# Sigmoids written into K itself, and a piece and its transpose loaded as one

**Profile.** The page is one execution under the profiler, slowest core; times in us unless marked ns, Lnnn a source line. Parts: engine busy times, 40 slices in busy tenths (PEclk is TensorE's granted clock), DMA queues, the critical chain, the costliest instruction groups (busy, mean ns, idle before and its releaser), DMA issues.

```text
span 89.4 us, 1320 instructions; the slowest of 8 cores (85.1 to 89.6 us)
## 1 busy us (share of the span) xinstructions
PE 67.0 (75%) x376; PEld 41.4 (46%) x376; DVE 61.7 (69%) x158; ACT 49.2 (55%) x137; POOL 28.7 (32%) x47
## 2 busy tenths in 40 slices
PE   0198769629979708999999879998699999992000
PEld 0164557228444309999554369433375533560000
DVE  4755635869795085789999977879968510698980
ACT  6549889939939823889650259612229652022131
POOL 6600000320093000050706510984955660004550
PEclk9999999985999985569999999999999999999855
DMA  1969999999999999999999999999500000000023
GB/s 41 194 191 269 210 325 355 335 337 327 307 268 326 323 313 319 322 312 289 294 274 230 297 316 283 318 339 366 195 15 0 7 0 0 0 0 4 15 103 117
DMA packets 8214, 19.08 MB, mean 213 GB/s; under 512 B 1040, under 2 KB 2320, under 8 KB 8208
## 3 DMA queue, kind: packets, MB, share of 16 engines
q1 hardware_dynamic: 8208, 19.01, 69.7%
HBM read 18.48 MB, written 0.52 MB: 213 GB/s over the span
## 4 chain that ended last, share of the span: by engine, by line
DMA 39%; PE 30%; DVE 14%; SPq 5%; issue 4%; ACT 2%; POOL 2%; DVEq 0%
DMA L<-lower 39%; PE Y L539 16%; PE BANKS L531 12%; DVE K L403 5%; SPq L257 2%; DVE K L417 2%; DVE sq_sum L467 2%; SPq L261 1%; POOL r L299 1%; PE BANKS L549 1%; DVE stats L459 1%; PE BANKS L525 1%; POOL Z L305 1%; ACT A L369 1%; DVE mean_diff L461 1%
## 5 line engine op out<-in xcount | busy, mean ns | idle before, releaser
L539 PE MATMUL Y<-K,Z 128*64 128x512 f32 (+2 forms) x192 | 30.4, 457 | 0.7 <-POOL Z L305 0.7
L403 DVE TENSOR_TENSOR K<-K,L 128x640 f32<-128x640 f32 (+7 forms) x25 | 22.4, 897 | 12.0 <-DMA L<-lower 12.0
L350 ACT ACTIVATE K<-BANKS 128x512 f32<-128x512 f32 (+3 forms) x37 | 18.8, 520 | 21.6 <-PE BANKS L531 21.4
L299 POOL TENSOR_TENSOR r<-deg_c,minus_half 128x1 f32<-128x1 f32 x16 | 14.5, 909 | 45.7 <-DVE deg_c L427 45.6
L531 PE MATMUL BANKS<-ident,K 128*128 128x128 f32 x120 | 19.0, 312 | 8.4 <-DVE deg_parts L417 8.4
L417 DVE CUSTOM_DVE_ANT_0 K<-K,A 128x640 f32<-128x640 f32 (+7 forms) x25 | 22.1, 885 | 3.6 <-ACT A L347 0.9
L531 PEld LDWEIGHTS BANKS<-ident,K 128*128 128x128 f32 x120 | 15.8, 161 | 11.3 <-issue 5.9
L539 PEld LDWEIGHTS Y<-K,Z 128*64 128x64 f32 x192 | 12.3, 136 | 17.6 <-issue 15.4
L347 ACT ACTIVATE A<-BANKS 128x512 f32<-128x512 f32 (+3 forms) x40 | 17.8, 563 | 1.5 <-PE BANKS L525 1.4
L525 PE MATMUL BANKS<-right,left 128*128 128x512 f32 (+3 forms) x40 | 15.2, 514 | 0.7 <-issue 0.7
L525 PEld LDWEIGHTS BANKS<-right,left 128*128 128x128 f32 x40 | 9.6, 262 | 4.6 <-ACT A L347 2.0
(11 more groups left out here) (37 smaller groups left out, 30.3 us busy)
## 6 DMA issues: line engine op xcount, KB each, us to landing
K<-upper SPq DMA_DIRECT2D x6, 384.0 KB, 9.6
L<-lower SPq DMA_DIRECT2D x6, 384.0 KB, 11.6
K<-upper SPq DMA_DIRECT2D x7, 320.0 KB, 5.7
L<-lower SPq DMA_DIRECT2D x7, 320.0 KB, 6.6
K<-upper SPq DMA_DIRECT2D x5, 448.0 KB, 11.7
L<-lower SPq DMA_DIRECT2D x5, 448.0 KB, 11.8
K<-upper SPq DMA_DIRECT2D x2, 512.0 KB, 9.3
L<-lower SPq DMA_DIRECT2D x2, 512.0 KB, 9.4
```

The lines of the kernel that those rows point to most:

```text
L299: pool.tensor_tensor(r[:, t:t + 1], deg_c[:, t:t + 1], minus_half[:, 0:1], ALU.pow).then_inc(r_made, 1)
L350: act.activation(K[:, j, blocks(a, b)], bank(i)[:, blocks(0, b - a)], ACT.Copy, accum_out=deg_parts[:, j, 2 + g:3 + g]).then_inc(bank_empt ...
L403: dve.tensor_tensor(own, own, L[:, c % NL, 0:P * (j1 - j0)], ALU.add).then_inc(dve_added, 1)
L539: last = pe.matmul(Y[C * h:C * (h + 1), k, 0:n1 - n0, :], Z[:, t, :], columns[:, h, n0:n1, :], start=(t == 0), stop=(t == T - 1))
```

**Timings so far.**

| | before |
|---|---|
| time, median of 3 runs | 92.37 us (92.2 to 94.2) |
| the profiled execution's own time | 91.51 us |
| its span on the core of the page | 89.4 us |
| PE (TensorE matmul) busy | 67.0 us (75%) |
| DVE (VectorE) busy | 61.7 us (69%) |
| ACT (ScalarE) busy | 49.2 us (55%) |
| POOL (GpSimd) busy | 28.7 us (32%) |
| DMA queue's share of 16 engines | 69.7% |
| read from HBM | 18.48 MB |
| chain that ended last | DMA 39%, PE 30%, DVE 14% |

**Reference program.**

```python
Ws = 0.5 * (W + jnp.swapaxes(W, -1, -2))
A = jax.nn.sigmoid(U @ U.T)
K = Ws * A[None, :, :]
deg = jnp.maximum(K.sum(axis=-1), EPS)
d = jax.lax.rsqrt(deg)
K = K * d[:, :, None] * d[:, None, :]
return w_scale * jnp.einsum('bnm,bmc->bnc', K, x)
...
x = _layernorm(x + _L0_gnn_ref(x, adj, L0_gnn_U, L0_gnn_w_scale), axis=-1)
```

**Patch.** The host now lays a piece of the upper half and its transpose side by side, and one transfer brings both into one of seven staging buffers S. VectorE adds the two halves inside the buffer. ScalarE writes the sigmoids into K's own place, and VectorE multiplies them there by the sum in the buffer, so the tensor A is gone. A buffer is free again once its piece is multiplied; before, a buffer of L was free after the add. The cuts are written out: row 0 has two pieces of 8 blocks (before three, of 5, 5 and 6), and there are 30 pieces in all. The order on TensorE and the lag of the degrees behind the pieces on VectorE are other ones. The scratch of the beginning and of the end lies in the last row of K and in S.

```diff
--- before.py
+++ after.py
@@ -8,9 +8,10 @@
 
 P = 128
 
-ROWS_PER_GROUP = (4,4,4,2,1,1)
-
-FIRST_ROW_BLOCKS = 6
+ROWS_PER_GROUP = (4, 4, 4, 2, 1, 1)
+
+
+CUTS = ((8,), (9,), (8,), (10,), (9,), (10,), (11,), (11,), (12,), (12,), (12,), (14,), (14,), (), (15,), ())
 MOST_BLOCKS = 8
 
 
@@ -21,15 +22,15 @@
 
 
 ORDER = """
-u0 u1 l2 u2 s1 l1 u3 l13 s1 l9 p0 s1 l7 p1 l4 s5
-l1 s8 p2 l3 s1 p3 p4 s1 p5 s8 p6 s1 p7 s1 p8 s1
-p9 s5 p10 s3 p11.0 p12.0 p13.0 p14.0 p15.0 p11.1 p12.1 k0 p13.1 p14.1 p15.1 p11.2
-p12.2 k1 p13.2 p14.2 p15.2 k2
+u0 u1 l2 u2 l1 u3 l4 s1 l4 p0 l8 s1 l7 s1 l1 p1
+l3 s4 l1 p2 s3 l1 s3 l1 s1 l1 s2 p3 l2 s1 l2 p4
+p5 l2 s4 p6 s6 p7 p8 s2 p9 s5 p10 p11.0 p12.0 s3 p13.0 p11.1
+p12.1 p11.2 p14.0 p12.2 p13.2 p15.0 p13.1 k0 p14.1 p15.1 p14.2 p15.2 k1 k2
 """
 
 
 
-DEGREE_LAG = (0, 1, 0, 1, 0, 1, 0, 1, 0, 1, 0, 1, 0, 1, 0, 0)
+DEGREE_LAG = (0, 1, 0, 0, 1, 1, 1, 1, 1, 1, 1, 1, 0, 1, 2, 2)
 
 PART_ENDS = (8, 14)
 
@@ -41,13 +42,13 @@
 
     chunks = []
     for t in range(T):
-        n = -(-(T - t) // (FIRST_ROW_BLOCKS if t == 0 else MOST_BLOCKS))
-        cuts = [t + (T - t) * i // n for i in range(n + 1)]
-        chunks += [(t, cuts[i], cuts[i + 1]) for i in range(n)]
+        cuts = (t,) + CUTS[t] + (T,)
+        chunks += [(t, a, b) for a, b in zip(cuts, cuts[1:])]
+    assert all(b - a <= MOST_BLOCKS for _, a, b in chunks)
     return chunks
 
 
-def adjacency_resnorm_kernel(nc, x, upper, lower, U, w_scale, out):
+def adjacency_resnorm_kernel(nc, x, both, U, w_scale, out):
     f32 = mybir.dt.float32
     f32r = mybir.dt.float32r
     ALU = mybir.AluOpType
...
@@ -117,24 +121,12 @@
     def fills_before_degree(t):
         return max([0] + [1 + fill_of("strip", s) for s in STRIPS if s[1] == t])
 
-
-    A_ROWS = 8
-    a_width = P * sum(T - t for t in range(A_ROWS))
-
-    def a_at(t):
-        return P * sum(T - u for u in range(0 if t < A_ROWS else A_ROWS, t))
-
-    def a_freed(t):
-        if t < A_ROWS:
-            return 0
-        end = a_at(t) + P * (T - t)
-        return 1 + max(c for c, (u, _, _) in enumerate(CHUNKS) if u < A_ROWS and a_at(u) < end)
-
     def count_to(items, c):
         return sum(i <= c for i in items)
 
-    NL = 4
-    NPART = 2 + NG
+    NS = 7
+    MOST_PIECES = max(len(cuts) + 1 for cuts in CUTS)
+    NPART = MOST_PIECES + NG
 
 
     SPLITS = ((0, QB), (QB, T))
@@ -148,8 +140,8 @@
             return ctx.enter_context(nc.semaphore(name))
 
         K = sb("K", [P, T, N])
-        A = sb("A", [P, a_width])
-        L = sb("L", [P, NL, MOST_BLOCKS * P])
+
+        S = sb("S", [P, NS, 2 * MOST_BLOCKS * P])
 
         left = sb("left", [P, N], f32r)
         right = sb("right", [P, N], f32r)
@@ -160,12 +152,13 @@
 
 
 
-        M_ROW = 6
-        M = A[:, a_at(M_ROW):a_at(M_ROW) + T * P].rearrange("p (t m) -> p t m", m=P)
-
-        YT = A[:, 0:2 * Q].rearrange("p (n m) -> p n m", m=P)
-        T1 = A[:, 2 * Q:2 * Q + T * C].rearrange("p (t c) -> p t c", c=C)
-        H = A[:, 2 * Q + T * C:2 * Q + 2 * T * C].rearrange("p (t c) -> p t c", c=C)
+        M_ROW = T - 1
+        M = K[:, M_ROW, :].rearrange("p (t m) -> p t m", m=P)
+
+
+        YT = S[:, 0, 0:T * C].rearrange("p (n m) -> p n m", m=P)
+        T1 = S[:, 1, 0:T * C].rearrange("p (t c) -> p t c", c=C)
+        H = S[:, 2, 0:T * C].rearrange("p (t c) -> p t c", c=C)
 
         ident = sb("ident", [P, P])
 
@@ -254,12 +247,10 @@
             def load_chunk(c):
                 t, j0, j1 = CHUNKS[c]
                 w = P * (j1 - j0)
-                sp.dma_start(K[:, t, blocks(j0, j1)],
-                             upper[flat_at[c]:flat_at[c + 1]].rearrange("(p m) -> p m", m=w)).then_inc(chunk_loaded[c], 16)
-                if c >= NL:
-                    sp.wait_ge(dve_added, c - NL + 1)
-                sp.dma_start(L[:, c % NL, 0:w],
-                             lower[flat_at[c]:flat_at[c + 1]].rearrange("(p m) -> p m", m=w)).then_inc(chunk_loaded[c], 16)
+                if c >= NS:
+                    sp.wait_ge(chunk_multiplied, c - NS + 1)
+                sp.dma_start(S[:, c % NS, 0:2 * w],
+                             both[2 * flat_at[c]:2 * flat_at[c + 1]].rearrange("(p m) -> p m", m=2 * w)).then_inc(chunk_loaded[c], 16)
 
             sp.dma_start(UN[:, :, :], U[:, :, :]).then_inc(u_loaded, 16)
             for c in range(NCH):
@@ -338,23 +329,18 @@
                     act.activation(left[0:UR, own], bank(i)[0:UR, :], ACT.Copy).then_inc(bank_emptied, 1)
                 elif kind == "logits":
                     t, j0, j1 = what
-                    if t == M_ROW and j0 == t:
-
-                        act.wait_ge(bank_filled, QUARTER_FILLS[-1] + 1)
-                    if a_freed(t) and j0 == t:
-                        act.wait_ge(chunk_multiplied, a_freed(t))
-                    at = a_at(t) + P * (j0 - t)
-                    act.activation(A[:, at:at + P * (j1 - j0)], bank(i)[:, blocks(0, j1 - j0)], ACT.Sigmoid).then_inc(bank_emptied, 1)
+                    act.activation(K[:, t, blocks(j0, j1)], bank(i)[:, blocks(0, j1 - j0)], ACT.Sigmoid).then_inc(bank_emptied, 1)
                 else:
                     g, j, a, b = what
                     act.activation(K[:, j, blocks(a, b)], bank(i)[:, blocks(0, b - a)], ACT.Copy,
-                                   accum_out=deg_parts[:, j, 2 + g:3 + g]).then_inc(bank_emptied, 1)
+                                   accum_out=deg_parts[:, j, MOST_PIECES + g:MOST_PIECES + g + 1]).then_inc(bank_emptied, 1)
 
             for i, (kind, what) in enumerate(FILLS):
                 empty(i, kind, what)
 
             act.wait_ge(ws_loaded, 16)
             act.activation(warm[:, :], ws[:, :], ACT.Sqrt).then_inc(table_loaded, 1)
+
 
             act.wait_ge(chunk_multiplied, NCH)
 
@@ -398,23 +384,21 @@
 
             def add(c):
                 t, j0, j1 = CHUNKS[c]
-                own = K[:, t, blocks(j0, j1)]
-                dve.wait_ge(chunk_loaded[c], 32)
-                dve.tensor_tensor(own, own, L[:, c % NL, 0:P * (j1 - j0)], ALU.add).then_inc(dve_added, 1)
+                w = P * (j1 - j0)
+                dve.wait_ge(chunk_loaded[c], 16)
+                dve.tensor_tensor(S[:, c % NS, 0:w], S[:, c % NS, 0:w], S[:, c % NS, w:2 * w], ALU.add).then_inc(dve_added, 1)
 
             def row_sum(c):
                 t = CHUNKS[c][0]
                 n = sum(u == t for u, _, _ in CHUNKS[:c])
-                part = n if n < 2 else n + NG - 2
-                return deg_parts[:, t, part:part + 1]
+                return deg_parts[:, t, n:n + 1]
 
             def multiply(c):
                 t, j0, j1 = CHUNKS[c]
                 own = K[:, t, blocks(j0, j1)]
-                at = a_at(t) + P * (j0 - t)
                 dve.wait_ge(bank_emptied, fills_before_mult(c))
                 dve.wait_ge(dve_added, c + 1)
-                dve.tensor_tensor_reduce(out=own, in0=own, in1=A[:, at:at + P * (j1 - j0)], scale=1.0, scalar=0.0,
+                dve.tensor_tensor_reduce(out=own, in0=own, in1=S[:, c % NS, 0:P * (j1 - j0)], scale=1.0, scalar=0.0,
                                          op0=ALU.mult, op1=ALU.add,
                                          accum_out=row_sum(c)).then_inc(chunk_multiplied, 1)
 
@@ -574,13 +558,13 @@
     nb, n, c = x.shape
     chunks = chunks_of(n // P)
 
-    def upper(a):
-
-        return np.concatenate([a[P * t:P * (t + 1), P * j0:P * j1].ravel() for t, j0, j1 in chunks])
+    def both(a):
+
+        return np.concatenate([np.concatenate([b[P * t:P * (t + 1), P * j0:P * j1] for b in (a, a.T)], axis=1).ravel() for t, j0, j1 in chunks])
 
     x = np.ascontiguousarray(x.reshape(nb, n // P, P, c).transpose(0, 2, 1, 3))
     U = np.ascontiguousarray(np.asarray(L0_gnn_U).reshape(n // P, P, -1).transpose(1, 0, 2))
-    maps = [{"x": x[i], "upper": upper(adj[i]), "lower": upper(adj[i].T), "U": U, "w_scale": ws} for i in range(nb)]
+    maps = [{"x": x[i], "both": both(adj[i]), "U": U, "w_scale": ws} for i in range(nb)]
     f32 = mybir.dt.float32
     nc = bacc.Bacc("TRN2", target_bir_lowering=False, num_devices=1, dynamic_dma_scratch_size=1024)
     ins = [nc.dram_tensor(name, a.shape, f32, kind="ExternalInput").ap() for name, a in maps[0].items()]
```

More of the change, by code:

```diff
@@ L111, in adjacency_resnorm_kernel @@
     QUARTER_FILLS = [fill_of("quarter", q) for q in range(NQ)]
+    assert all(i > QUARTER_FILLS[-1] for i, (kind, what) in enumerate(FILLS) if kind != "quarter" and T - 1 in what[:2])
     def fills_before_mult(c):
```

**Outcome.** Faster: a run takes 3.4% less time than it did.

The changed kernel takes 89.22 us (median of 4 runs, 89.06 to 89.35) against 92.43 us for the kernel before in the same comparison: a ratio of 0.966 with a 95% interval of 0.963 to 0.969, faster by about 3.2 us. The profiled execution took 89.15 us; the spans of its cores lie between 84.5 and 87.1 us.

The account below looks back on a forecast made before the run. The prediction took the stream of adjacency pieces into the core to bound the kernel for two thirds of its time. 92.4 us, minus 2.4 for filled weak stretches, plus 0.2 for five more pieces, gave about 90.2 us, range 87.6 to 92.7.

Parts of the forecast that it names:

- The term that was right in the main: Stream of adjacency pieces bounds two thirds of the time; queue running seven pieces ahead brings the stream about 2.4 us earlier.
- one transfer as bookkeeping: Loading: a piece and its transpose become one transfer, no bytes or arithmetic removed; no time of its own in the sum.
- The two weak stretches of the stream: 40 to 50 us at 274 GB/s and 60 to 65 us at 263; filled to 323, together about 2.4 us.
- a backlog of fixed length: TensorE after the stream: chain from 64.00 us, products from 70.55 us take 5.73 us; length kept, so end follows stream.
- The stretch from 60 to 65 us: Late stream at 263 GB/s; filled to 323 GB/s, 0.30 MB would come earlier.
- The stream's term: Weak stretches filled to 323 GB/s: 0.49 MB and 0.30 MB come earlier, together about 2.4 us off.
- Five more pieces: VectorE, busy 9.25 of 10 us from 40 to 50 us: five more adds and multiplies cost 0.2 us, an estimate.
- The danger named, a late first pair: Beginning: first pair grows from 0.63 to 1 MB, lands about 2 us later; if never made up, about 94.5 us.
- the thin stretch: Stream from 40 to 50 us, at 274 GB/s; filled to 323 GB/s, 0.49 MB would come earlier.

**Why the prediction was right, and what it left out.**

The prediction said faster, 90.2 us; the kernel took 89.2 us. Direction and range held. Two of its steps missed, and the sum came near for reasons that are only half its own.

**The main cause.** The kernel is faster because its stream of pieces is done earlier, and that takes two parts of the change together: seven buffers, and long runs, that is one run of bytes per partition for a piece and its transpose, twice as long as a run that brings only one of the two. With the cuts and the order of the kernel before, seven buffers with short runs took 1.004 of the time before, four buffers with long runs 0.997, and seven with long runs 0.976, that is 90.0 us. (Four with short runs is the kernel before itself, which also loads one half of a pair straight into K and frees a buffer after the add.) The new cuts with the new order bring it to 0.966.

**The term that was right in the main.** Loads did set the pace, and a deeper run-ahead does fill the stretch from 40 to 50 us. The table has the mean rate over the eight cores in GB/s; what the core that was served least had loaded by 60 us (each window's rate times its length, added up); for the core with the longest span, when its last piece landed and how long the kernel ran on from there; and the median time.

| kernel | 20 to 30 us | 30 to 40 us | 40 to 50 us | least MB by 60 us | last piece lands, us | from there to the end, us | median us |
|---|---|---|---|---|---|---|---|
| before | 321 | 328 | 299 | 17.12 | 65.7 | 23.9 | 92.4 |
| seven buffers, short runs in two transfers, old cuts and order | 313 | 319 | 322 | 17.39 | 65.7 | 24.4 | 92.6 |
| four buffers, long runs, old cuts and order | 320 | 322 | 296 | 17.24 | 67.7 | 22.8 | 92.0 |
| seven buffers, long runs, old cuts and order | 328 | 331 | 334 | 17.90 | 63.5 | 24.2 | 90.0 |
| seven buffers, short runs in one transfer, new cuts and order | 311 | 317 | 320 | 17.32 | 66.7 | 22.3 | 91.5 |
| changed kernel | 327 | 325 | 332 | 17.77 | 63.9 | 23.1 | 89.2 |

The least-served core of the changed kernel has 0.65 MB more by 60 us, at 325 GB/s 2.0 us of stream, and on the slowest core the last piece lands 1.8 us earlier; the prediction had counted 2.4 us. With seven buffers and long runs but the old cuts and order it lands 2.2 us earlier. As means over the eight cores the changed kernel's differences are smaller, 0.35 MB and 0.5 us.

**The step that failed: one transfer as bookkeeping.** The prediction said that the change removes no bytes, and gave the joint transfer no term in the sum. The two weak stretches of the stream, from 40 to 50 and from 60 to 65 us, were to be filled to 323 GB/s by the buffers alone. With seven buffers and short runs the weak stretch was filled, to 322 GB/s, but the stretches before it ran at 313 and 319 GB/s where the kernel before had 321 and 328, and the time was 92.6 us. With the new cuts and order, short runs took 91.3 us in two transfers and 91.5 us in one, against 89.2 us with long ones. From 20 to 50 us the mean is 316 GB/s with short runs in one transfer and 328 GB/s with long ones. Over 18.48 MB that is an estimate of 2.2 us, and the last piece lands 2.8 us later. The DMA engines were busy all that time in both (a mean share of 0.99 to 1.00), so what changed is how much a busy engine moves. Why the kernel before held 321 and 328 GB/s with runs as short is open: it has four buffers, but it also loads one half of a pair into K and frees a buffer after the add, and no run changed one of these by itself with short runs.

The Trainium skill, DMA: Bandwidth & Descriptors, section "Why small descriptors are slow (HBM only)", tells of a fixed overhead of about 3 cycles for each packet, beside one cycle for each beat of 32 bytes. With the 5328 and 9168 packets of 19.01 MB that the kernels with long and short runs in one transfer had, 3568 and 2074 bytes each, that is an estimate of 3 cycles in 115 and 3 in 68, 2.6% and 4.4%, if the profile's packets are those of the page. The trace agrees in direction, but its difference is larger, 328 against 316 GB/s or nearly 4%. Packets alone do not order the kernels either: seven buffers with short runs and the old cuts had the same 8208 packets as the kernel before and ran slower from 20 to 40 us, and four buffers with long runs had 4608 and ran no faster there.

**The step that failed: a backlog of fixed length.** The end was to follow the stream, with TensorE's backlog as it was, and smaller pieces at the end got no term. From the landing of the last piece to the end the kernel before takes 23.9 us and the changed kernel 23.1 us on the slowest core, 23.8 and 22.6 us as means over the cores. The new cuts and order do this: with seven buffers and long runs but the old cuts and order it was 24.2 us, with the last piece landing at nearly the same time. With the order and lags alone put back, the kernel took 90.3 us, with the cuts and the order put back 90.0 us, so this term, which the sum did not have, is worth some 0.8 us; the 95% intervals of the two ratios to the kernel before (0.963 to 0.969 with the new cuts and order, 0.967 to 0.985 with the old ones) overlap by a little. With short runs in two transfers the new cuts and order are worth 1.3 us (92.6 against 91.3 us), and there the intervals are apart; with four buffers and long runs they cost 0.7 us (92.0 against 92.7 us). TensorE's idle time is a poor guide to this term: ahead of strips it fell from 8.4 to 1.6 us, while that ahead of products rose from 0.7 to 3.3 us, and the 7.3 us of waits that came back with the old order went with 1.1 us of the end.

**The stretch from 60 to 65 us** was to be filled, for 0.9 of the 2.4 us of the stream; it was emptied, 150 GB/s on the slowest core where 263 were, because more had come earlier. The 263 GB/s were the end of the stream: core 1 of the kernel before had 1.3 MB left at 60 us, which at 323 GB/s would have landed by about 64 us, an estimate, where the last piece landed at 65.7 us. So there was time to gain in this stretch, but how much of the 1.8 us comes from it is not told apart.

**Luck.** The stream's term came out near its size only because the long runs, which had no term, kept the rate up: seven buffers without them gained nothing. The 90.2 us are close to the 90.0 us of seven buffers and long runs alone, and most of what is missing to 89.2 us is the shorter backlog.

**The small terms.** Five more pieces were put at 0.2 us; VectorE's busy time rose by 0.5 us (61.7 to 62.2 us), and how much of that the end pays was not tried. The danger named, a late first pair, was real: on the slowest core of each kernel the first add begins at 8.86 us in place of 7.08 us, nearly the 2 us that were feared, and TensorE is busy 4.71 us in the first 10 us where it had 5.18. From 30 to 40 us TensorE is busy 10.00 of 10 us, where it had 7.25, and the kernel is 3.2 us faster all the same; whether the late start costs part of that was not tried.

**What to carry to other kernels.**

Where eight cores stream from memory with their DMA engines busy all the time, lay out in memory what is used together so that each partition receives one long run, and look at bytes moved per busy engine, not at the busy share. Count buffers and run length as one decision: here, with the old cuts and order, either alone was worth nothing and both were worth 2.4%. An engine's idle time in the middle of a kernel is a poor measure of what its order costs: 7.3 us of waits that came back, all over by 43.67 us, went with 1.1 us of the end.

**What was not expected of the hardware.**

- Seven buffers with short runs were no faster than the kernel before with four (ratio 1.004, 0.998 to 1.011): the thin stretch was filled, and the full ones ran slower, 313 and 319 GB/s where 321 and 328 were. That it is the number of transfers under way that does this is not shown.
- With two transfers for a pair that each read every other run of one joint block, so with gaps, the kernel took 95.5 us; with the same runs from two blocks without gaps it took 91.3 us. In the first 5 us the mean over the cores was 72 GB/s with gaps, 112 GB/s with such runs in one transfer without gaps, and 118 GB/s in the changed kernel.
- Single issues on the queue took up to 4.33 us with gaps, but also up to 3.67 us in one transfer with short runs and no gaps, where the changed kernel's loads have 1.32 us at most.
- One transfer or two for a pair made no difference that can be told from these runs (91.5 and 91.3 us, with short runs and the new cuts and order).
- The highest mean rate over the eight cores in any of these stretches was 334 GB/s. The Trainium skill, HBM Reference, section Specifications (TRN2), puts the share of a core at about 358 GB/s when both cores of a domain stream; the trace lies under that.
